# The temperature net moved ahead of the output projections behind the last steady batch

**Profiler page.** How to read it: one execution, slowest core, us unless ns; L and a number is a source line. 1 busy time by engine, 2 the same in 40 slices (tenths; PEclk the granted TensorE clock), 3 DMA queues, 4 the chain that set the end, 5 groups by cost and what they waited for, 6 DMA issues and landing times.

```text
span 750.9 us, 13103 instructions
## 1 busy us (share of the span) xinstructions
PE 643.9 (86%) x4902; PEld 544.7 (73%) x4902; DVE 521.9 (69%) x1090; ACT 400.3 (53%) x698; POOL 338.4 (45%) x338
## 2 busy tenths in 40 slices
PE   4877989988999898899889889989954866987786
PEld 4865968877977887798788779878843655886542
DVE  7656878757783875768387577837735774488987
ACT  5634446645553664555355455536652667697700
POOL 3403413751591385149137615914756557143300
PEclk9999899999999999989999999989966986998899
DMA  9664373243516224251623435161464013000002
GB/s 270 202 191 127 90 256 107 95 147 119 194 34 227 91 109 154 106 199 34 227 83 117 126 136 198 34 207 61 172 128 189 1 30 112 1 1 0 1 22 65
DMA packets 52186, 87.56 MB, mean 117 GB/s; under 512 B 16568, under 2 KB 44344, under 8 KB 49564
## 3 DMA queue, kind: packets, MB, share of 16 engines
q1 hardware_dynamic: 47692, 81.77, 33.2%
q10 hardware_dynamic: 4432, 4.97, 1.8%
HBM read 40.74 MB, written 4.92 MB: 61 GB/s over the span
## 4 chain that ended last, share of the span: by engine, by line
PE 60%; DVE 18%; ACT 8%; issue 5%; POOL 3%; SPq 2%; DMA 1%; ACTq 1%; POOLq 0%; DVEq 0%
PE psum L639 34%; PE psum L738 8%; PE psum L723 6%; PE psum L755 5%; DVE neg_max L1437 3%; DVE e_stats L1443 3%; DVE g_act L1797 2%; PE psum L1033 2%; POOL e_sum L517 2%; DVE g_q L1798 1%; ACT g_size L1400 1%; ACT kh L1083 1%; DVE w_abs L1533 1%; DVE kl L1431 1%; SPq L400 1%
## 5 line engine op out<-in xcount | busy, mean ns | idle before, releaser
L517 POOL TENSOR_TENSOR e_sum<-e_sum,e 128x400 f32<-128x400 f32 (+1 forms) x128 | 134.2, 1049 | 72.8 <-ACT e L1130 66.6
L1437 DVE TENSOR_REDUCE neg_max<-psum 100x1 f32<-100x722 f32 x128 | 114.7, 896 | 68.7 <-PE psum L723 68.6
L1118 ACT ACTIVATE e<-psum,neg_max 100x722 f32<-100x722 f32 x128 | 110.3, 863 | 96.2 <-DVE neg_max L1437 95.7
L1443 DVE BATCH_NORM_STATS2 e_stats<-e 100x6 f32<-100x361 f32 x256 | 123.3, 523 | 5.4 <-ACT e L1118 5.3
L738 PEld LDWEIGHTS psum<-qs,k 128*128 128x128 f32 (+1 forms) x768 | 97.8, 194 | 21.4 <-ACT e L1130 18.8
L738 PE MATMUL psum<-qs,k 128*128 128x100 f32 (+1 forms) x768 | 97.0, 271 | 16.8 <-ACT e L1130 15.6
L517 POOL TENSOR_TENSOR e_sum<-e 128x400 f32<-128x400 f32 x32 | 34.0, 1063 | 165.2 <-ACT e L1130 140.9
L1130 ACT ACTIVATE e<-psum 128x400 f32<-128x400 f32 x192 | 86.5, 502 | 16.1 <-PE psum L738 14.4
L1431 DVE SCALAR_TENSOR_TENSOR kl<-psum,bk_c,kh 128x362 fp32r<-128x362 f32 (+1 forms) x64 | 37.3, 588 | 70.7 <-ACT kh L1083 70.7
L639 PE MATMUL psum<-ctx_lo,wk_hi 128*128 128x362 f32 (+1 forms) x224 | 82.7, 369 | 0.0
L723 PE MATMUL psum<-k,q 128*100 128x362 f32 (+1 forms) x256 | 71.6, 366 | 10.7 <-ACT e L1118 6.3
(11 more groups left out here) (184 smaller groups left out, 1254.2 us busy)
## 6 DMA issues: line engine op xcount, KB each, us to landing
k<-kh SPq DMA_DIRECT2D x64, 181.0 KB, 2.9
k<-kh SPq DMA_DIRECT2D x64, 180.0 KB, 2.3
ctx_raw<-in_ctx_t SPq DMA_DIRECT2D x7, 1444.0 KB, 6.5
k<-kl SPq DMA_DIRECT2D x32, 181.0 KB, 3.7
k<-kl SPq DMA_DIRECT2D x32, 180.0 KB, 2.7
ctx_raw<-in_f_w SPq DMA_DIRECT2D x4, 1365.5 KB, 7.3
qs<-q_soft_hl ACTq DMA_DIRECT2D x24, 200.0 KB, 2.3
q<-q_parts SPq DMA_DIRECT2D x21, 200.0 KB, 2.9
```

What stands on the lines that cost most here:

```text
L517: pool.tensor_tensor(acc, e2[0:n, (v - 1) % NE, :] if kt == 1 else acc, e2[0:n, v % NE, :], ALU.add).then_inc(e2_added, 1)
L1118: nc.scalar.activation(e1[:, h % 2, :], scores_of(h % 2), ACT.Exp, bias=neg_max[:, stat_col(h) : stat_col(h) + 1]).then_inc(e1_ready, 1)
L1437: dve.tensor_reduce(neg_max[:, s : s + 1], scores_of(h % 2), AX.X, ALU.max, negate=True).then_inc(max_done, 1)
L1443: last = dve.bn_stats(e_stats[:, h, n, :], e1[:, h % 2, HALF * n : HALF * (n + 1)])
```

**Starting point.**

| what | before |
|---|---|
| median of 3 runs | 755.16 us (752.29 to 757.04) |
| profiled execution, its own time | 752.78 us |
| profiled execution, span in the trace | 750.9 us |
| PE busy | 643.9 us (86%) |
| DVE busy | 521.9 us (69%) |
| ACT busy | 400.3 us (53%) |
| POOL busy | 338.4 us (45%) |
| chain that ended last, by engine | PE 60%, DVE 18%, ACT 8%, issue 5%, POOL 3% |
| mean granted TensorE clock | 0.913 |

**Reference program.**

```
x = x + tanh(g_xattn) * xattn(layernorm(x), ctx, ctx)
x = x + tanh(g_ffn)   * ffn(layernorm(x))

# xattn, for each batch and head
qk     = Q @ K.T
scores = qk / sqrt(dk);  probs = softmax(scores)
feats  = [mean(scores), mean(max(scores)), mean(var(probs))]
hidden = gelu(w1 @ feats + b1); hidden = gelu(w2 @ hidden + b2)
t      = exp(clip(w3 @ hidden + b3, log 0.1, log 10))
out    = softmax(qk / (2 t)) @ V
result = concat_heads(out) @ Wo.T + bo

# ffn: weights to -1, 0, 1 times a scale; tokens to 8-bit levels
h = silu(depthwise_conv3(quant(x) @ quant(w1).T)); y = quant(h) @ quant(w2).T
```

**Modification.** On TensorE the temperature net's matmuls go ahead of the first two projections, with one projection ahead of the net's last transpose and one behind it. Projections write PSUM banks 0, 1 and 6 in turn. Batches 1 and 3 get buffers of their own for the high and low part (`o_hi2`, `o_lo2`, in room that the later tokens use). On ScalarE the copy of batch 2's high part goes behind the transfer of the tempered queries, and the sign of a weight part (`sign_w1(1)`) goes behind it. Waits follow the new buffers.

```diff
+        o_hi2, o_lo2 = overlay(R_K4 + 4 * SLOT + B * D + 2 * G * SQ + 2 * D, ("o_hi2", [P, G, SQ], F32R), ("o_lo2", [P, G, SQ], F32R))
...
+        def o_bank(b):
+
+            return (0, 1, 6)[b % 3]
+
+        def o_parts(b):
+
+            return (o_hi2, o_lo2) if b in (1, 3) else (o_hi, o_lo)
...
             def outputs_low(b):
...
                 pool.wait_ge(o_hi_done, b + 1)
-                pool.tensor_tensor(o_lo[:], heads_out[:, b], f32(o_hi[:]), ALU.subtract).then_inc(o_split, 1)
+                hi, lo = o_parts(b)
+                pool.tensor_tensor(lo[:], heads_out[:, b], f32(hi[:]), ALU.subtract).then_inc(o_split, 1)
...
                 pe.wait_ge(o_split, b + 1)
-                if b >= 2:
-                    pe.wait_ge(o_used, b - 1)
-                project(bank(b % 2, p1=SQ), lambda c: ((o_hi[:, c, :], wo_lo[:, c, :]), (o_hi[:, c, :], wo_hi[:, c, :]),
-                                                       (o_lo[:, c, :], wo_hi[:, c, :])), o_ready)
+                if b >= 3:
+                    pe.wait_ge(o_used, b - 2)
+                elif b == 2:
+                    pe.wait_ge(v_done, KT * B)
+                hi, lo = o_parts(b)
+                project(bank(o_bank(b), p1=SQ), lambda c: ((hi[:, c, :], wo_lo[:, c, :]), (hi[:, c, :], wo_hi[:, c, :]),
+                                                           (lo[:, c, :], wo_hi[:, c, :])), o_ready)
...
             sums(i - 1, G - 1)
-            project_out(0)
-            project_out(1)
             mlp(i, 0)
             mlp(i, 1)
             mlp(i, 2)
+            project_out(0)
             mlp(i, 3)
+            project_out(1)
             project_out(2)
             pair(i, 0)
             project_out(3)
...
             def outputs_high(b):
 
                 act.wait_ge(o_added, b + 1)
-                if b:
-                    act.wait_ge(o_ready, b)
-                nc.scalar.copy(o_hi[:], heads_out[:, b]).then_inc(o_hi_done, 1)
+                if b == 1:
+                    act.wait_ge(pv_done, NST * (B - 1))
+                elif b:
+                    act.wait_ge(o_ready, b - 1 if b < 5 else b)
+                nc.scalar.copy(o_parts(b)[0][:], heads_out[:, b]).then_inc(o_hi_done, 1)
...
             outputs_high(0)
-            sign_w1(1)
             outputs_high(1)
             gelu(i, 0)
             gelu(i, 1)
-            outputs_high(2)
             inverse_t(i)
             load_soft_q(i)
+            outputs_high(2)
+            sign_w1(1)
             deviations(1, 0, 2)
...
             def outputs_low(b):
...
                 dve.wait_ge(o_hi_done, b + 1)
-                dve.tensor_tensor(o_lo[:], heads_out[:, b], f32(o_hi[:]), ALU.subtract).then_inc(o_split, 1)
+                if b == 4:
+                    dve.wait_ge(o_split, b)
+                hi, lo = o_parts(b)
+                dve.tensor_tensor(lo[:], heads_out[:, b], f32(hi[:]), ALU.subtract).then_inc(o_split, 1)
...
             def residual(b):
...
-                dve.scalar_tensor_tensor(out=x1[:, b, :], in0=bank(b % 2, p1=SQ), scalar=gate[0:SQ, 2:3], in1=x1[:, b, :],
+                dve.scalar_tensor_tensor(out=x1[:, b, :], in0=bank(o_bank(b), p1=SQ), scalar=gate[0:SQ, 2:3], in1=x1[:, b, :],
```

**Predicted.** It took a chain of hand-offs, from features through net and queries to VectorE's quantisation, as the bound, no engine being full; of 3.5 to 7 us reaching the last batch's attention it took 5.5, giving 749.5 us, from 744 to 754.5.

**After the run.** The edit saved 0.81% of the run time.

With the change the kernel takes 749.0 us (744.85 to 750.08, 7 runs) against 756.29 us for the kernel before, measured beside it in 7 runs; the ratio of the runs is 0.9919, with a 95% interval of 0.9892 to 0.9946 (the two medians alone give 0.9904, inside it). Later runs of the kernel before bring its median to 754.45 us over 23 runs, so the gain is some 5.5 to 7.3 us of median. The two profiled executions differ by 4.4 us in span.

The account below looks back on a forecast made before the run.

Parts of the forecast that it names:

- the additions on GpSimd would cap the gain: GpSimd: bias additions still start near 570 us, so batch 3's low part can only follow near 580, 3.5 us earlier.
- the net's earlier start takes away 8.2 us: TensorE: features ready at 558.27 us, net's first matmul at 566.57 behind two projections; the change removes these 8.2 us.
- The speed-up of the query arithmetic: VectorE: two operations of 1.31 and 1.52 us leave GpSimd's additions for medians of 0.58 each, at least 1.7 us.
- The additions were put near 570 us and the low part near 580: GpSimd: additions still start near 570 us behind the third copy; batch 3's low part moves from 583.52 to near 580.
- The first residual was put near 571.3: VectorE: residuals start after the first addition, near 571.3 us, not behind the query arithmetic at 576.6, gaining about 5.
- the quantisation would slow down under the additions: VectorE: part of the quantisation moves under GpSimd's additions and slows down; no size of its own given.
- the one from batch 3's low part to the last batch's attention: After the low part: 3.5 to 7 us reach the last batch's attention, whose chain shifts as a whole; 5.5 us taken.
- The projection ahead of the net's last transpose: TensorE: this projection may run at half clock (0.50, 12 matmuls busy 5.1 us before), but overlaps with the query arithmetic.
- its case for slower: Query arithmetic stays slow, each extra half-clock projection costs 2.5 us, additions end after 583: about 757 us; slower by over 1%: 0.06.

**Why the prediction was right, and which of its steps was not.**

The forecast was 749.5 us from a gain of 5.5 us; measured were 749.0 us and a ratio of 0.9919 (0.9892 to 0.9946). The main cause of the gain: projection 4, the output projection of batch 4, started 4.6 us earlier after the features were ready (28.0 instead of 32.6 us), and the stage, from the features being ready to the copy of batch 7's attention output, became as much shorter, 77.2 instead of 81.7 us. Before, projection 4 was held up by its own low part on VectorE, which stood behind the query arithmetic and the quantisation of two batches; this came 5.8 us earlier and no longer held it up. What then bound it was batch 3's low part on GpSimd, through projection 3 ahead of it, and this came 5.1 us earlier (20.1 instead of 25.3 us after the features). The low parts came earlier because the second buffers and the third bank freed copies and projections from waiting for one another, and because the net, going first, let the queries leave before the additions began.

- That the additions on GpSimd would cap the gain was right. The queries left 12.35 us earlier, and 4.6 us arrived. With the eight additions left out, which frees VectorE's residuals and quantisation as well, the stage lost another 4.6 us and the time fell to 745.5 us; with batch 3's low part put behind six of them, the stage lost another 1.1 us, which the time (749.2 us) could not resolve.
- The step that the net's earlier start takes away 8.2 us was right as a motion (558.50 instead of 566.57 us) and misleading as a price. With the net first but one pair of buffers and two banks the queries left just as early, and the kernel took 754.25 us, 1.0009 (0.9986 to 1.0031) of before: the copy of batch 2 waited 6.7 us for projection 1, and the additions slid back to 577.5 us. The forecast did not give the buffers a share. With the second buffers and the third bank alone the ratio was 0.9963 (0.9944 to 0.9983); the rest needs both. No run tells the buffers from the bank.
- The speed-up of the query arithmetic was set at 1.7 us or more from two operations; VectorE's part of the chain gave 4.3 us in all (12.35 less 8.07), and the queries were issued at 564.3 and not near 566.5 us.
- The additions were put near 570 us and the low part near 580; they started at 568.6, took 9.90 instead of 10.66 us, and the low part started at 578.5: a gain of 5.0 us, not 3.5. The first residual was put near 571.3, some 5 us earlier; it started at 569.95 instead of 576.66, 6.7 us earlier.
- That the quantisation would slow down under the additions was right for batch 0: its first pass took 1.95 us beside the additions instead of 0.49, its second 2.13 us beside GpSimd's next operations instead of 1.13. The two passes of batch 1 became faster, 0.49 and 0.48 us instead of 1.78 and 1.12.
- The step that failed is the one from batch 3's low part to the last batch's attention: the forecast let 3.5 to 7 us pass on as a whole and held neither a cost of the half clock nor a gain at projection 4. The projection ahead of the net's last transpose did run slowly and was hidden. But projection 3, which waited 4.0 us for its low part, ran at a granted clock of 0.53 and took 5.37 us, where it had taken 3.0 before: 2.4 us back. The forecast had that price, 2.5 us, only in its case for slower. The count of slow projections did not rise: behind the net it was projection 2 before (5.29 us), which lay outside the chain that ended last, and is now projection 3, which lies on it. In the other direction TensorE no longer waited 2.0 us ahead of projection 4 for VectorE's low part. So 5.0 less 2.4 plus 2.0 makes the 4.6 us of the trace. That the two missing terms nearly cancel, so that the forecast of 5.5 us came near, is luck.

The trace shows 4.4 us of span; the ratio stands for 6.1 us (4.1 to 8.2). The difference lies inside the spread of single runs, no trace assigns it, and it stays open.

**What to carry to other kernels.**

Moving a waiting chain forward pays only where the next in-order list lets it through: here an 8 us head start, in the order tried, was worth nothing until second buffers and a third bank let a copy on another engine go earlier too. Before pricing such a move, follow from the freed work to the first instruction that still stands behind something unmoved, and price that instruction; then follow the chain before and the chain after to the point where they meet, here projection 4, as the wait that binds may be on another engine in each. When a dependent matmul group is moved behind a new wait, price it at the low clock as well.

**What the runs showed of the hardware.**

GpSimd's additions slow some VectorE operations and leave others alone. Operations with two inputs in SBUF went from 0.58 to 1.31 and 1.53 us beside them, and a cast from 0.37 to 1.31 us, while the residual, which reads PSUM and one SBUF tensor, took 0.73 to 0.75 us beside them and without. The Trainium skill, SBUF — State Buffer, section "Who interferes with whom", says that a VectorE instruction with two SBUF inputs contends with a GpSimd instruction that reads SBUF, and that one with at most one such input outside the two-port modes does not; this case's traces agree for the two-input operations and the residual, and do not show to which of the two the cast belongs.

A transfer issued earlier need not land as much earlier. Before, the four query transfers landed 2.3 us (median of three) and, for the last, 1.8 us after issue, with the DMA engines idle ahead of them; after the change they were issued while weight loads still filled the DMA engines (a busy share of 1.02 from 560.9 to 565.4 us), and took 5.5 us (median of three) and 7.9 us for the last, of 6.2 KB, which landed near 574.1 us instead of 580.4. The loads had ended in between, near 573 us (a busy share of 0.62 from 572 to 573 us, 0.06 from 573 to 574); that they held the transfers up is inferred, as no run moved them. The first scores, which before stood behind projection 2 and now waited 2.5 us for the last transfer, moved by 8.5 us (574.20 instead of 582.66) where the issue had moved by 12.35.
